# Input sums read in two halves in a group's last two steps, the low weights of one gate split around the high weights of another, and one wait taken off the low part of h

## The diff under test

Three edits, with the counters of the semaphores adapted:

```diff
-            def low_weights(g):
-                for k in range(M):
+            def low_weights(g, halves=range(M)):
+                for k in halves:
...
                     if u == 0:
-                        pe.wait_ge(xw_whole_done, r + AHEAD)
+                        pe.wait_ge(xw_whole_done, M * (r + AHEAD))
                     mm = input_product(u // KD, u % KD, bass.ds((r + AHEAD) * U + LAG, U), U)
-                    if u == U - 1:
+                    if u >= U - M:
                         mm.then_inc(xw_done, 1)
...
                 low_weights(G)
-                low_weights(I)
+                low_weights(I, range(1))
                 pe.wait_ge(h_lo_done, t + 1)
                 high_weights(F).then_inc(f_done, 1)
+                low_weights(I, range(1, M))
                 high_weights(G)
...
-            def input_whole(ps):
-                dve.scalar_tensor_tensor(out=xw_whole[:].rearrange("p c u b -> p c (u b)"), in0=ps,
+            def input_whole(ps, m):
+                half = slice(m * 4, m * 4 + 4)
+                dve.scalar_tensor_tensor(out=xw_whole[:, half].rearrange("p c u b -> p c (u b)"), in0=ps[:, half],
...
             def h_low(u, t):
-                dve.wait_ge(h_hi_done, t + 1)
+
                 dve.wait_ge(h_done, t + 1)
...
                     keep_cell(t)
-                    if inputs and u == 0:
-                        dve.wait_ge(xw_done, r + 1)
-                        input_whole(xw_ps[:, 0:C * UB].rearrange("p (c n) -> p c n", c=C))
+
+                    if inputs and u >= U - M:
+                        m = u - (U - M)
+                        dve.wait_ge(xw_done, M * r + m + 2)
+                        input_whole(group_ps, m)
...
-            group(0, False, True)
-            with dve.Fori(1, R - 1) as r:
+            with dve.Fori(0, R - AHEAD) as r:
                 group(r, True, True)
+            group(R - 2, True, False)
             group(R - 1, False, False)
```

More of the change, by code:

```diff
@@ L378, in _ @@
             dve.wait_ge(bias_scaled, 3)
-            def input_whole(ps):
-                dve.scalar_tensor_tensor(out=xw_whole[:].rearrange("p c u b -> p c (u b)"), in0=ps,
+            def input_whole(ps, m):
+                half = slice(m * 4, m * 4 + 4)
+                dve.scalar_tensor_tensor(out=xw_whole[:, half].rearrange("p c u b -> p c (u b)"), in0=ps[:, half],
                                          scalar=scale_a[:, 0:1],
-                                         in1=bias_sb[:].unsqueeze(2).to_broadcast([P, C, UB]),
+                                         in1=bias_sb[:, half].unsqueeze(2).to_broadcast([P, 4, UB]),
                                          op0=ALU.mult, op1=ALU.add).then_inc(xw_whole_done, 1)
@@ L391, in cut_part0 @@
             def cut_part0(r):
-                dve.wait_ge(xw_whole_done, r + 1)
+                dve.wait_ge(xw_whole_done, M * (r + 1))
                 dve.tensor_copy(input_part(r, 0), whole).then_inc(xw_part0_done, 1)
@@ L414, in _ @@
             first_ps = xw_ps[:, 0:C * AHEAD * UB].rearrange("p (c a n) -> p c a n", c=C, a=AHEAD)
-            input_whole(first_ps[:, :, 0])
+            for m in range(M):
+                input_whole(first_ps[:, :, 0], m)
             for cut in CUTS:
@@ L418, in _ @@
             dve.wait_ge(xw_cut, 1)
-            input_whole(first_ps[:, :, 1])
+            for m in range(M):
+                input_whole(first_ps[:, :, 1], m)
+            group_ps = xw_ps[:, 0:C * UB].rearrange("p (c n) -> p c n", c=C)
             dve.wait_ge(cleared, 6)
@@ L477, in add_x, with group @@
                    .then_inc(out_done, 1)
-            def group(r, inputs, cut_next):
+            def group(r, cut_next, inputs):
                 for u in range(U):
```

## The program it belongs to

```python
def step(carry, xw_t):                      # xw_t: x_t @ Wx + b, one of 1024
    prev_h, prev_c = carry
    a = xw_t + prev_h @ Wh                  # 256 x 1024 weights
    i = jax.nn.sigmoid(a[:, :Hdim])
    f = jax.nn.sigmoid(a[:, Hdim:2 * Hdim])
    o = jax.nn.sigmoid(a[:, 2 * Hdim:3 * Hdim])
    g = jnp.tanh(a[:, 3 * Hdim:])
    next_c = f * prev_c + i * g
    next_h = o * jnp.tanh(next_c)
    return ((next_h, next_c), next_h)
...
x = x + lstm(x, cond_1024, Wx, Wh, b)
```

## Baseline

| | us |
|---|---|
| median of 3 executions | 2131.4 |
| lowest and highest | 2130.52 and 2131.66 |
| the profiled execution, its own time | 2133.41 |
| its span, first to last instruction | 2131.5 |

### Its profile

One profiled execution on the slowest core, in us unless ns is written; L12 is line 12 of the kernel. 1 busy time (PEld: TensorE's weight loads), 2 busy tenths in 40 slices (PEclk: granted clock), 3 DMA queues, 4 the chain that ended last, 5 costly groups with the idle time before them and its releaser, 6 DMA issues.

```text
span 2131.5 us, 119953 instructions
## 1 busy us (share of the span) xinstructions
PE 1984.3 (93%) x46044; PEld 1885.9 (88%) x46044; DVE 1413.0 (66%) x9683; ACT 616.8 (29%) x4099; POOL 5.5 (0%) x8
## 2 busy tenths in 40 slices
PE   7999999999999999999999999999999999999997
PEld 7889898898898988989889889898898988988986
DVE  5666666666666666666666666666666666666666
ACT  2222222222222222222222222222222222222222
POOL 1000000000000000000000000000000000000000
DMA  2000000000000000000000000000000000000000
GB/s 81 0 0 0 0 0 0 0 0 0 0 0 0 0 0 0 0 0 0 0 20 0 0 0 0 0 0 0 0 0 10 0 0 0 0 0 0 0 9 4
DMA packets 1719, 6.63 MB, mean 3 GB/s; under 512 B 416, under 2 KB 672, under 8 KB 1568
## 3 DMA queue, kind: packets, MB, share of 16 engines
q1 hardware_dynamic: 1696, 6.30, 0.8%
HBM read 4.20 MB, written 2.10 MB: 3 GB/s over the span
## 4 chain that ended last, share of the span: by engine, by line
PE 84%; DVE 8%; issue 5%; ACT 2%; DVEq 0%; POOLq 0%; DMA 0%; SPq 0%; POOL 0%
PE xw_ps L241 21%; PE o_ps L235 13%; PE f_ps L219 11%; PE gi_ps L227 10%; PE gi_ps L219 10%; PE o_ps L211 6%; PE f_ps L227 6%; PE f_ps L200 4%; DVE c_ps L445 1%; DVE scan_in L438 1%; ACT tanh_c_ps L326 1%; DVE xw_whole L381 1%; PE f_ps L197 1%; DVE h_parts L457 1%; PE gi_ps L197 1%
## 5 line engine op out<-in xcount | busy, mean ns | idle before, releaser
L241 PE MATMUL xw_ps<-x_sb,wx_sb 128*128 (+1 forms) x2016 | 619.6, 403 | 97.1 <-DVE xw_whole L381 90.2
L241 PEld LDWEIGHTS xw_ps<-x_sb,wx_sb 128*128 128x128 f32 x2016 | 521.8, 321 | 103.5 <-issue 95.3
L316 ACT ACTIVATE tanh_f<-f_sum_ps 128x4 f32<-128x4 f32 x1024 | 177.3, 173 | 1230.9 <-DVE f_sum_ps L426 1230.9
L426 DVE TENSOR_REDUCE f_sum_ps<-f_ps 128x4 f32<-128x8 f32 x1024 | 179.0, 175 | 280.8 <-PE f_ps L227 262.0
L227 PE MATMUL gi_ps<-h_parts,w_hi 128*128 128x8 f16 x8184 | 361.3, 167 | 0.0
L219 PE MATMUL gi_ps<-h_parts,w_lo 128*128 128x4 f16 x8184 | 360.3, 166 | 0.0
L235 PE MATMUL o_ps<-h_parts,w_hi 128*128 128x2 f16 x8184 | 360.3, 166 | 0.0
L219 PE MATMUL f_ps<-h_parts,w_lo 128*128 128x2 f16 x4092 | 270.6, 170 | 41.4 <-DVE h_parts L457 10.6
L211 PE MATMUL o_ps<-xw_sb,ident 128*128 (+1 forms) x3072 | 296.5, 173 | 2.4
L219 PEld LDWEIGHTS gi_ps<-h_parts,w_lo 128*128 128x128 f16 x8184 | 297.4, 104 | 0.0
L227 PEld LDWEIGHTS gi_ps<-h_parts,w_hi 128*128 128x128 f16 x8184 | 297.4, 104 | 0.0
(11 more groups left out here) (57 smaller groups left out, 2670.4 us busy)
## 6 DMA issues: line engine op xcount, KB each, us to landing
x_sb<-x_p SPq DMA_DIRECT2D x1, 1984.0 KB, 11.1
wx_sb<-w_x SPq DMA_DIRECT2D x1, 1024.0 KB, 5.0
wh_sb<-w_h SPq DMA_DIRECT2D x1, 1024.0 KB, 6.8
out_p<-out_sb SPq DMA_DIRECT2D x1, 1020.0 KB, 4.0
out_p<-out_sb SPq DMA_DIRECT2D x1, 512.0 KB, 2.7
out_p<-out_sb SPq DMA_DIRECT2D x1, 448.0 KB, 2.5
out_p<-out_sb SPq DMA_DIRECT2D x1, 68.0 KB, 1.6
x_sb<-x_p SPq DMA_DIRECT2D x1, 64.0 KB, 4.7
```

The source lines that it names most:

```text
L241: return pe.matmul(xw_ps[:, chunk * n * B:(chunk + 1) * n * B], w_tile(wx_sb, m, g, k), x_sb[:, ts, k, :], start=(k == 0), stop=(k == KD - 1))
L316: act.activation(tanh_f[:], f_sum, ACT.Tanh, scale=unscale_reg).then_inc(tanh_f_done, 1)
L426: dve.tensor_reduce(f_sum.rearrange("p (m b) -> p m b", b=B), f_ps[:, :, 0].rearrange("p m s b -> p m b s"), AX.X, ALU.add).then_inc(f_sum ...
```

## Timing with the edit

New time over old: 0.9395, so faster.

| | before | changed |
|---|---|---|
| median, us (4 runs each) | 2130.96 | 2001.57 |
| lowest and highest | 2130.22 and 2131.66 | 2000.38 and 2004.74 |
| ratio, 95% interval | | 0.9395 (0.9379 to 0.9411) |
| the profiled execution: time, span | 2133.41, 2131.5 | 2002.13, 2000.3 |

The change takes off 129.4 us; 124.6 were forecast, and the time of 2001.57 lies 5.4 under the predicted 2007. The page's head against the earlier trace rows and two of its DMA queues (packets, MB, share), which the last experiments come back to. PE's busy share has gone from 93% to 98%.

A forecast was written before the change was run, and what follows sets the result against it. One chain of 1024 steps bounds the kernel, plus a 1.68 us stall at each group's start. Gains of 83.7 (group starts) and 40.9 us (steps), 124.6 in all, take the median of 2131.4 to 2007; range 1990 to 2030.

The forecast's parts named there:

- The wait, and what is late behind it: Group's start: PE's wait for input sums goes, PE's own sequence is late next, 0.18 us behind h.
- the kept loss of a group: Group's start: 0.33 us of the 1.68 stays, gaining 1.35 us for each of 62 groups, 83.7 us.
- by which h comes late in step 15: Step 15 on DVE: h still comes 0.05 us late, counted into each group's remaining loss.
- the other 0.28: From step 15's first low product to step 0's: 2.20 us, 0.28 more than a new step of 1.916.
- f's sum behind the branch: Step 15 on DVE: f's sum at 1011.91, after a half input sum of 0.32 us; PE later still.
- The step: Normal step: the scan comes 0.04 us earlier, limited by g's and i's tanh; 40.9 us over 1023 steps.
- The carry held: Normal step: DVE's work on g's and i's sum keeps the carry from moving; 2043 us, 7%.
- The wait was free: Normal step: h's low part comes no earlier, PE idles, the scan is 0.02 to 0.03 later; 2073 us, 4%.
- The stall stays: Group's start: PE still waits for a late counter, only the step's gain is left; 2090 us, 3%.
- A turn of weights drains PE: Normal step on PE: the added turn between low and high weights costs up to 0.19 us; 2201 us, 3%.
- A start that costs nothing: Group's start: no loss remains; 1987 us or a little less, 5%.

The follow-up runs named there:

- the last experiments: Version without an input product in step 0, with two groups per pass of DVE's loop: 2095.79 us; with PE's loop in pairs as well: 2164.9 us.
- part 3 alone: Kernel before, with only the wait for h's high part taken off h's low part on DVE: 2109.7 us, ratio 0.9891.
- part 1 alone: Kernel before, with only the input sums changed, read in halves at steps 14 and 15: 2051.15 us, ratio 0.9615.
- part 2 alone: Kernel before, with only f's high products put ahead of two low ones of i: 2149.74 us, ratio 1.0078.
- parts 2 and 3 together: Kernel before, with f's high products ahead of two low ones of i and h's low part on one wait, sums left in step 0: 2076.45 us.

## Review

### Why the prediction was right, and where it was off

**The wait, and what is late behind it.** PE's row in the waits is gone, and what is late next in step 0 is PE, as argued: 0.22 behind h, 0.18 forecast. The run without a product in step 0 shows it from the other side, since there the lateness is gone. From the low products of step 15 to those of step 0 it is 2.17 us, 2.20 forecast. Both lengths that the forecast took from rows held: f's bank 1.34 behind h (1011.00 to 1012.34 before, 1010.28 to 1011.62 now), and 1.05 from there, 1.07 forecast. What makes them long the prediction did not ask. The runs show it: 0.16 in the first is the branch of PE's loop, 0.11 in the second the wait for a counter that is full.

**The mis-sized term** is the kept loss of a group: 0.33 in the sum, 0.273 measured. The step of it that failed is the 0.05 "by which h comes late in step 15", which I carried over from the trace of before. In the changed kernel h of step 15 is on time (DVE idles 0.16 ahead of it, at 1010.28). The run of part 3 alone has it on time too, with the old place of the sums, and part 1 alone, with both waits; part 2 alone, where DVE's code is that of before, has it late (DVE idle 0.21). So the lateness belonged to DVE's code as it was, and either edit of that code took it away; what made it stays open. Of the other 0.28, 0.273 was found. The loss before was 1.693 over all groups, not 1.68. So the group's start gave 62 x 1.42 = 88 us, 83.7 forecast.

**f's sum behind the branch** came 0.86 behind h (forecast: 1011.91 less 1011.00 is 0.91). The half sum took 0.34 against 0.32. As argued, DVE's lateness there was covered, since PE was later still.

**The step**: 0.041 against 0.04, 42 us against 40.9. Each part of the argument can be read off: part 2 alone loses 0.026, part 3 alone wins 0.014, and together they win 0.041, since each lets the other work. f's sum gained 0.064 over all steps (0.854 to 0.790 behind h), not 0.055; that was worth nothing, as the scan goes by g's and i's tanh. Any further gain for f alone would be hidden by that branch.

**The sum**: 88 + 42 = 130 us, against 131.3 between the two profiled executions.

**The rivals.** *The carry held*: it starts at 1003.83, while g's and i's sum runs from 1003.69 to 1003.88, so DVE does not hold it; refuted. *The wait was free*: refuted by part 3 alone (0.07 us), and the cost of part 2 without it is the 0.026 that this rival had. *The stall stays*: refuted by the waits. *A turn of weights drains PE*: part 2 alone made the turn 1023 times and lost 0.026 a step, not 0.19, and f's loads did not move; refuted. *A start that costs nothing*: 0.273 remains, the 0.16 and the 0.11 of PE. DVE's 0.07 lies beside them and is covered; it shows only where PE is relieved, as 0.047 in the run without a product in step 0. The run with PE's wait moved bought 0.11 of PE's share for 0.06 elsewhere.

The expectations for the experiments missed more than the forecast did, in two respects. They counted parts 2 and 3 in the normal step alone; where the stall stayed, they made the group's start cheaper too, by 10 us (part 3) and 12 us (both). And they left out what an edit does to an engine's code as such: step 15's late h, a third of part 3's 10 us, went with an edit elsewhere; part 1 alone, and the same with four more instructions, showed a stall, 7 and 6 us; and two groups in a pass made the code too long to stay, 98 us.

### What to carry to other kernels

Where a wait is removed, find out first what comes next behind it, and count that; here it was PE's own sequence, worth 0.27 us a group, of which the branch of its loop made 0.16 and a wait for a full counter 0.11. Two edits of a few hundredths can be worthless or worse alone and pay together, when each only lets a second operand arrive: look which of two inputs comes last before moving either. And ahead of unrolling a loop further, look at the instruction queues' packets: here doubling the body cost 3.3 us for each branch of DVE, more than all that the branch cost before.

### What the runs showed of the hardware that was not expected

- A second wait on DVE, for an operation that ends 0.07 us ahead of the other one waited for: 0.07 us (h's low part 0.33 against 0.26 behind h). On PE a wait for a counter that was full cost 0.11 in step 0, and one ahead of h's wait 0.06.
- The branch of DVE's loop with one group in a pass: 0.07 us at f's sum with half an input sum in front of it, nothing visible without (parts 2 and 3 together); with two groups 3.3 us. The branch of PE's loop with one group: f's bank 1.34 to 1.36 behind h instead of 1.17; with two, 1.9 us more in step 0 (3.83 against 1.889).
- Stalls of 0.10 to 0.12 us in every pass of a loop at one place of DVE's code: with four instructions put ahead of the loop, the one in step 11 was gone and one stood in step 1. The instruction queue had its usual 6 packets in both runs, so it is no fetch over that queue; what it is stays open, like the 0.006 a step of part 1 alone.
